# Stage one's inverse square root: from ScalarE and VectorE to one power operation of GpSimd per batch

## The edit

The square root of ScalarE, the reciprocal of VectorE and the three VectorE operations of a Newton step are taken out. GpSimd waits for `var`, raises it to the power -0.5 in one `tensor_tensor` per batch, and VectorE waits for that. GpSimd's exponent is one constant column, broadcast over the batch. There are 16 pairs of images in all, so 32 batches.

```diff
+                def pixel_root(p, kk, batch):
+                    n = (h * PAIRS + p) * 2 + batch
+                    at = batch_at(batch)
+                    width = GRP * 2 * len(BATCHES[batch])
+                    pool.wait_ge(var_ready, n + 1)
+                    settle(pool)
+                    nc.gpsimd.tensor_tensor(out=rstd[:, kk, at], in0=var[:, kk, at], in1=minus_half(width),
+                                            op=ALU.pow).then_inc(rstd_ready, 1)
+                with pool.Fori(0, PAIRS // 2) as it:
+                    for kk in range(2):
+                        for batch in range(2):
+                            pixel_root(2 * it + kk, kk, batch)
...
-                def take_root(p, kk, batch):
-                    act.wait_ge(var_ready, (h * PAIRS + p) * 2 + batch + 1)
-                    at = batch_at(batch)
-                    nc.scalar.activation(root[:, kk, at], var[:, kk, at], ACT.Sqrt).then_inc(root_ready, 1)
-
...
                 def scales(p, kk, batch):
 
-                    n = (h * PAIRS + p) * 2 + batch
-                    at = batch_at(batch)
-                    dve.wait_ge(root_ready, n + 1)
-                    v.reciprocal(rec[:, kk, at], root[:, kk, at]).then_inc(newton, 1)
-                    dve.wait_ge(newton, n * 3 + 1)
-                    v.scalar_tensor_tensor(out=nt[:, kk, at], in0=rec[:, kk, at], scalar=-0.5, in1=rec[:, kk, at],
-                                           op0=ALU.mult, op1=ALU.mult).then_inc(newton, 1)
-                    dve.wait_ge(newton, n * 3 + 2)
-                    v.tensor_tensor(nv[:, kk, at], nt[:, kk, at], var[:, kk, at], ALU.mult).then_inc(newton, 1)
-                    dve.wait_ge(newton, n * 3 + 3)
-                    v.scalar_tensor_tensor(out=rstd[:, kk, at], in0=nv[:, kk, at], scalar=1.5, in1=rec[:, kk, at],
-                                           op0=ALU.add, op1=ALU.mult).then_inc(rstd_ready, 1)
-                    dve.wait_ge(rstd_ready, n + 1)
+                    dve.wait_ge(rstd_ready, (h * PAIRS + p) * 2 + batch + 1)
```

More of the change, by code:

```diff
@@ L283, in conv_attention_kernel @@
         settled = {e.engine: sem(f"settled_{n}") for n, e in
-                   (("act", nc.scalar), ("dve", nc.vector), ("pe", nc.tensor), ("sp", nc.sync))}
+                   (("act", nc.scalar), ("dve", nc.vector), ("pe", nc.tensor), ("sp", nc.sync), ("pool", nc.gpsimd))}
         ZEROS = 6
@@ L749, in squares @@
                             square(p, kk, g)
-                        take_root(p, kk, batch)
                 for kk in range(2):
```

## The computation

```python
def _forward(x, ln_g, ln_b, w_dw3, ...):
    mu = x.mean(axis=1, keepdims=True)
    var = x.var(axis=1, keepdims=True)
    x1 = (x - mu) * jax.lax.rsqrt(var + EPS)       # stage one: one inverse root per pixel
    x1 = x1 * ln_g[None, :, None, None] + ln_b[None, :, None, None]
    x2 = jax.nn.silu(dw_conv(x1, w_dw3, ...))      # stage two: depthwise convolutions
    s = dw_conv(x2, w_dw5, ...) + dw_conv(x2, w_dw7, ...) + x_t + x_f
    ...                                            # stage three: gate, mix, group norm, skip
# second layer: attention over channels within heads, then a projection
```

## Baseline

| | |
|---|---|
| median of three runs | 1401.66 us |
| the profiled execution's own time | 1402.15 us |
| its span | 1400.3 us |
| TensorE busy | 1216.5 us (87%) |
| VectorE busy | 946.4 us (68%) |
| ScalarE busy | 585.6 us (42%) |
| GpSimd busy | 23.3 us (2%), 46 instructions |
| window 53 to 125 us, in stage one of the first half (72 us): VectorE, TensorE, ScalarE, GpSimd busy | 64.32, 40.25, 24.73, 0.00 us |

### Profiler output for the unedited kernel

One profiled execution on the slowest core, in us unless ns is written; L12 is line 12 of the kernel. 1 busy time (PEld: TensorE's weight loads), 2 busy tenths in 40 slices (PEclk: granted clock), 3 DMA queues, 4 the chain that ended last, 5 costly groups with the idle time before them and its releaser, 6 DMA issues.

```text
span 1400.3 us, 25746 instructions
## 1 busy us (share of the span) xinstructions
PE 1216.5 (87%) x8358; PEld 721.5 (52%) x8358; DVE 946.4 (68%) x1995; ACT 585.6 (42%) x1129; POOL 23.3 (2%) x46
## 2 busy tenths in 40 slices
PE   4555999999999899899767659999999998998896
PEld 4553444454444555566456524444444455565554
DVE  6889566666665377776677876666666645776775
ACT  2332333333333567676523323333333337675762
POOL 0000000000000000000000000000000000000000
PEclk9896999999999899999978989999999999999998
DMA  8863444444443022234377645444444410243222
GB/s 162 158 134 120 123 127 127 130 131 131 131 131 88 1 93 93 93 125 153 93 176 138 138 127 132 131 130 128 128 127 125 130 51 1 94 144 134 93 93 93
DMA packets 85514, 162.94 MB, mean 116 GB/s; under 512 B 8000, under 2 KB 73792, under 8 KB 81488
## 3 DMA queue, kind: packets, MB, share of 16 engines
q1 hardware_dynamic: 84384, 161.80, 41.8%
q10 hardware_dynamic: 1072, 0.35, 0.3%
HBM read 135.94 MB, written 26.18 MB: 116 GB/s over the span
## 4 chain that ended last, share of the span: by engine, by line
issue 75%; PE 10%; DVE 8%; DMA 3%; ACT 2%; SPq 1%; POOL 1%; DVEq 0%; POOLq 0%; ACTq 0%
PE ps L652 2%; PE ps L589 2%; PE ps L689 2%; DVE zs L992 2%; PE ps L699 2%; DMA y<-mb 1%; DVE sg L962 1%; DMA xb<-x 1%; PE ps L575 1%; SPq L348 1%; DVE mb L1166 1%; ACT sq L739 1%; POOL sm L454 0%; PE ps L482 0%; DVE xb L1214 0%
## 5 line engine op out<-in xcount | busy, mean ns | idle before, releaser
L770 ACT ACTIVATE zs<-ps 127x448 f32 (+1 forms) x128 | 120.7, 943 | 433.6 <-PE ps L527 433.6
L527 PE MATMUL ps<-mb,tm 128*128 128x432 f16 (+3 forms) x1344 | 252.9, 344 | 5.2 <-DVE mb L1046 3.5
L527 PE MATMUL ps<-mb 128*128 128x432 f16 (+3 forms) x1344 | 249.7, 342 | 0.0
L482 PE MATMUL ps<-k,xb 128*128 128x128 f32 x896 | 128.3, 312 | 85.5 <-DVE zs L992 46.5
L1042 DVE CAST mb<-mb 128x448 f16<-128x448 f32 x128 | 50.4, 394 | 213.9 <-ACT mb L764 213.8
L527 PEld LDWEIGHTS ps<-mb,tm 128*128 128x128 f16 x1344 | 127.1, 98 | 127.8 <-issue 21.2
L527 PEld LDWEIGHTS ps<-mb 128*128 128x128 f16 x1344 | 126.4, 98 | 120.0 <-issue 21.4
L482 PEld LDWEIGHTS ps<-k,xb 128*128 128x128 f32 x896 | 123.3, 225 | 90.8 <-DVE zs L992 67.8
L1024 DVE TENSOR_TENSOR mb<-zs,mb 128x448 f16<-128x448 f16 (+1 forms) x128 | 118.7, 927 | 21.1 <-DVE mb L1021 13.8
L589 PE MATMUL ps<-sg,mixT 128*128 128x448 f32 x224 | 110.7, 576 | 6.0 <-ACT sg L809 3.4
L1043 DVE TENSOR_REDUCE xsum<-mb 128x448 f32 (+1 forms) x128 | 115.3, 901 | 0.0
(11 more groups left out here) (140 smaller groups left out, 1341.2 us busy)
## 6 DMA issues: line engine op xcount, KB each, us to landing
xb<-x SPq DMA_DIRECT2D x32, 1568.0 KB, 9.5
tm<-tabm_dram SPq DMA_DIRECT2D x64, 448.0 KB, 3.7
mb<-tabm_dram SPq DMA_DIRECT2D x64, 448.0 KB, 3.8
y<-mb SPq DMA_DIRECT2D x15, 1568.0 KB, 9.4
t<-tab_dram SPq DMA_DIRECT2D x64, 168.0 KB
mb<-tab_dram SPq DMA_DIRECT2D x64, 168.0 KB
t<-tab_dram SPq DMA_DIRECT2D x64, 22.5 KB
mb<-tab_dram SPq DMA_DIRECT2D x64, 22.5 KB
```

Source lines behind the costliest of these rows:

```text
L482: mm = nc.tensor.matmul(ps[:, g, rr * P:(rr + 1) * P], xb[kk][:, (GRP * g + rr) * P:(GRP * g + rr + 1) * P], cent, start=True, stop=True)
L527: mm = nc.tensor.matmul(bank[:, cols(lo, hi)], tm[j][:, a, o:o + P], x2h[:, j % 2, b, cols(lo + d, hi + d)], start=(n_ == 0), stop=(n_ == ...
L770: nc.scalar.activation(channel(c)[0:VALID, :], ps[0:VALID, 2 + j % 2, 0:COLS], ACT.Copy).then_inc(conv_kept, 1)
```

## Forecast, written ahead of the run

VectorE, in order, was taken to bound stage one, idling through each power: 155 us of powers and handing over come, 46 us of old root go, so 1402 + 109 = 1511 us, range 1450 to 1525 us.

## Measured

Run time went up by 7.9%.

The kernel with the change took 1511.98 us, the median of four runs (1507.15 to 1514.23), beside 1403.7 us for the kernel before (1396.59 to 1406.84). The ratio is 1.0786, with a 95% interval of 1.0759 to 1.0813: 108 us slower.

The account below looks back on a forecast made before the run.

Parts of the forecast that it names:

- What bounds stage one: Stage one: VectorE, busy 64.32 of 72 us, runs in order, so the inverse root's whole latency is on the path.
- The price of the power: GpSimd's power per batch: 548 ns for one column, 152 ns per further one; 4.04 us for 24, 5.26 us for 32.
- The rival: GpSimd's power works many columns together, about 0.9 us per batch; about 1385 us; faster by over 1% had chance 0.06.
- half the price per column: GpSimd's power at half the step from one to two columns would give about 1455 us; no chance of its own.
- handing over: Passing each batch from VectorE to GpSimd and back adds about 0.2 us each time.
- The sum of the wait: VectorE's wait for the powers in stage one: 4.24 + 5.46 = 9.7 us per pair, 155 us over 16 pairs.
- What could be hidden: Stage one: little; squares waiting for buffers and TensorE waiting for banks already have slack, neither gaining nor losing much.
- TensorE's clock: TensorE's granted clock in stage one: the prediction gave it no term or size.

## Afterwards

### Why the prediction was right, and where it was off

The main cause: a power on GpSimd costs 157 ns for each column of 128 numbers, and in stage one VectorE stands idle for all of it, 162.1 us over 32 batches, where the old root took about 45 us. With a multiplication in the power's place, and nothing else changed, the kernel took 1376.23 us instead of 1511.98; with the same powers taken beside the old root, into a tile that nobody reads, 1400.6 us, the time of the kernel before (ratio 1.0004).

The forecast was 1511 us, and the measured time 1511.98 us. That agreement is better than the steps behind it, and that is luck: the forecast had VectorE's new wait 7 us too short and missed 9 us of other waits that vanished, and the two cancelled.

- **What bounds stage one.** Held: VectorE's program is in order, so the root's latency is on the path. With every power taken twice, VectorE's wait and stage one both grew by 151.9 us.
- **The price of the power.** The forecast took 548 ns for one column and 152 ns for each further one from powers that the kernel already had, and carried that from 2 columns to 24 and 32: 4.04 and 5.26 us. Measured were 4.16 and 5.41 us, at 157 ns per column. A straight line through two neighbouring points was a bold step by a factor of 16, which nothing in the trace before bore out; here it held. The rival, that many columns are worked together and a batch takes 0.9 us, fell: with the power on half of each batch's columns and a cheap multiplication on the rest, 12 and 16 columns took 2.27 and 2.90 us, on the same line. The time that the forecast gave for half the price per column, about 1455 us, is wrongly added: at 76 ns per further column the powers take 2.30 and 2.90 us, a pair pays 5.6 us with its two times 0.2 us of handing over, and 1402 + 16 x 5.6 - 46 gives 1446 us, just below the range that was stated (1450 to 1525 us).
- **The sum of the wait.** Mis-sized: 155 us were forecast and VectorE waited 162.1 us. The powers took 153.1 us against 149 forecast, and the handing over 9.0 us (0.28 us per batch) against 6.4.
- **What could be hidden.** This step failed. The forecast said that TensorE and the squares would neither gain nor lose much. In fact VectorE's wait for squares, which the forecast left unchanged, fell from 16.9 to 8.0 us. Before, the third pair of each half started late, since TensorE waited for its load of x; that cost VectorE 3.0 us in the first half and 5.0 us in the second. A slower stage one gives the load time to arrive: after the change VectorE waits for squares only at the start of each half. TensorE's timeline before, and then after, at the third pair of the first half (start us, us, ..., [idle before <- releaser]):

```profile
45.30 8.18 PE L482 MATMUL ps<-k,xb 128*128 128x128 f32 x56 [9.69 <-DMA xb<-x]
```

```profile
49.59 5.81 PE L494 MATMUL ps<-k,xb 128*128 128x128 f32 x32 [5.93 <-DVE zs L986]
```

The releaser changes from the load to VectorE. So the account reads: 162.1 us of waiting come, the old root's 45.0 us go (28.5 us of the four removed VectorE operations, 10.0 us of waiting for ScalarE's square root, the rest gaps between them), and 8.9 us of waiting for squares go: 108 us. Stage one grew by 107.3 us. The multiplication in the power's place, which makes stage one faster than before (192.2 us for both halves, against 212.8), shows the reverse: VectorE's wait for squares rose to 24.7 us.

- **TensorE's clock.** The forecast left it out, and that was harmless, though the clock moved: in the first half's stage one the granted clock was 0.85 before (TensorE busy for 59.74 of 105 us) and 0.70 after (78.12 of 160 us). The median centring matmul went from 275 to 421 ns, a sign of more of them at the lower of the two levels, 1.2 instead of 2.4 GHz. But TensorE waits for VectorE to free banks; with every power taken twice the clock fell on to 0.64, and stage one still grew by VectorE's wait alone.

The page "GPSIMD Engine Reference" of the Trainium skill, section "Engine selection", puts GpSimd at about half VectorE's speed for elementwise additions, multiplications and maxima with two inputs. This case agrees in direction only: a multiplication of 32 columns took 238 ns on GpSimd, against 191 ns for VectorE's own in the old Newton step, a quarter longer and not twice as long. The power is another matter: 5414 ns for the same shape.

### What to carry to other kernels

Before an operation is moved to an idle engine, look for it in the trace in two widths: the step between them is the price per column (here it held up to 32 columns), and one narrow example looks cheap only because it is narrow. Fewer instructions and less busy time say nothing where the new operation's latency stands between two parts of an in-order program; what counts is that engine's wait, batch by batch. When such a stage slows, look also for waits on loads that vanish, and expect them back when it gets faster.

### What was not expected of the hardware

- GpSimd's power is slow in itself, and not by fetching its operands. A multiplication on the same operands costs (238 - 226) / 8 = 1.5 ns per further column, the power 157 ns, about a hundred times as much, and the line is straight from 1 to 32 columns (0.55, 0.70, 2.27, 2.90, 4.16 and 5.41 us for 1, 2, 12, 16, 24 and 32).
- 153 us of GpSimd's powers running beside VectorE left its operations as they were: 745 and 680 ns with and without them. The page "GPSIMD Engine Reference" of the Trainium skill, section "Key points", says that GpSimd shares its SBUF interfaces with VectorE, and that this contends with VectorE's instructions that run in a mode with two ports or have two inputs in SBUF. This trace shows no contention for instructions of the second kind: in the kernel with the powers beside the old root, all 96 operations of the Newton step, each with two inputs in SBUF, ran while a power did, and the multiplication among them took 192 ns, against 191 ns in the kernel before (32 columns).

```profile
90.40 5.41 POOL L452 TENSOR_TENSOR spare<-sg,k 128x32 f32<-128x32 f32 x1 [2.12 <-DVE sg L987]
...
91.13 0.19 DVE L999 TENSOR_TENSOR sg<-sg 128x32 f32<-128x32 f32 x1
```

Whether a GpSimd operation that takes its operands faster would disturb VectorE, no run here shows.
